# Turning and centring the sums by one matrix in the epilogue of a graph attention kernel

### Which function is being tuned?

```python
score = (Kh[src] * Qh[dst] * (1.0 / np.sqrt(D)) * Ee).sum(-1)
score = jnp.exp(jnp.clip(score, -5.0, 5.0))
msg = Vh[src] * score[..., None]
wV = jax.ops.segment_sum(msg, dst, num_segments=n)      # n = 6250 nodes, H*D = 64 features
...
x = _layernorm(x + wV)        # (h - mean) / sqrt(var + 1e-05) over the 64 features
```

### Which lines change?

The prologue makes a 64 x 64 matrix `center`, the identity less 1/64 everywhere. In the epilogue TensorE multiplies each piece of `acc` by it in place of the transpose, so that a bank in PSUM is turned and centred at once. VectorE's row sums and subtractions go. ScalarE squares out of PSUM; for the banks 0, 2 and 4 it also copies the bank to `c_sb`, from which GpSimd scales. VectorE scales the banks 1, 3, 5 and 6 directly out of PSUM.

```diff
+POOL_SCALES = (0, 2, 4)
...
+        center = sb("center", [F, F], F32)
...
                         dve.wait_ge(ident_set, 1)
+                        dve.tensor_scalar(center[:, :], ident[0:F, 0:F], -1.0 / F, None, ALU.add).then_inc(center_made, 1)
...
-                        mm = pe.transpose(h_of(c)[:, k, :], acc[:, cols_of(c).start + k:NPAD:NT], ident[0:F, 0:F])
-                    mm.then_inc(h_turned, 1)
+                        mm = pe.matmul(h_of(c)[:, k, :], acc[:, cols_of(c).start + k:NPAD:NT], center[:, :],
+                                       start=True, stop=True)
+                    mm.then_inc(h_centered, 1)
...
-                    act.activation(sq_sb[:, c % 2, 0:n, :], c_sb[:, cols_of(c), :], ACT.Square).then_inc(squared, 1)
+                    act.activation(sq_sb[:, c % 2, 0:n, :], h_of(c), ACT.Square).then_inc(squared, 1)
                     if c >= 1:
                         root(c - 1)
+                    if c in POOL_SCALES:
+                        act.copy(c_sb[:, cols_of(c), :], h_of(c)).then_inc(c_kept, 1)
...
-                def sum_rows(c):
-                    dve.wait_ge(h_turned, c + 1)
-                    dve.tensor_reduce(h_sum[:, cols_of(c)], h_of(c), AX_X, ALU.add).then_inc(h_summed, 1)
-
-                def center(c):
-                    dve.wait_ge(h_summed, c + 1)
-                    dve.scalar_tensor_tensor(out=c_sb[:, cols_of(c), :], in0=wide(h_sum, c), scalar=-1.0 / F,
-                                             in1=h_of(c), op0=ALU.mult, op1=ALU.add).then_inc(h_centered, 1)
...
-                sum_rows(0)
-                sum_rows(1)
-                center(0)
-                for c in range(last):
-                    center(c + 1)
-                    if c + 2 <= last:
-                        sum_rows(c + 2)
+                def scale(c):
+                    if c not in POOL_SCALES:
+                        dve.wait_ge(rstd_made, c + 1)
+                        dve.tensor_tensor(y_sb[:, cols_of(c), :], h_of(c), wide(rstd, c), ALU.mult).then_inc(y_scaled, 1)
+
+                for c in range(len(OUT_COLS)):
+                    sum_squares(c)
                     if c >= 1:
                         invert(c - 1)
-                    sum_squares(c)
-                invert(last - 1)
-                sum_squares(last)
+                        scale(c - 1)
                 invert(last)
-
-                dve.wait_ge(rstd_made, last + 1)
-                dve.tensor_tensor(y_sb[:, cols_of(last), :], c_sb[:, cols_of(last), :], wide(rstd, last),
-                                  ALU.mult).then_inc(last_done, 1)
+                scale(last)
...
-                for c in range(last):
+                for n, c in enumerate(POOL_SCALES):
+                    pool.wait_ge(c_kept, n + 1)
                     pool.wait_ge(rstd_made, c + 1)
```

More of the change, by code:

```diff
@@ L239, in gnn_kernel @@
         limits_joined = sem("limits_joined")
+        center_made = sem("center_made")
         h_centered = sem("h_centered")
-        h_turned = sem("h_turned")
-        h_summed = sem("h_summed")
+        c_kept = sem("c_kept")
         squared = sem("squared")
@@ L249, in gnn_kernel @@
         y_done = sem("y_done")
-        last_done = sem("last_done")
+        y_scaled = sem("y_scaled")
         y_stored = sem("y_stored")
@@ L1155, in gnn_kernel @@
         sq_sb = sb("sq_sb", [P, 2, max(OUT_COLS), F], F32)
-        h_sum = sb("h_sum", [P, NT], F32)
         var = sb("var", [P, NT], F32)
@@ L1178, in _ @@
             def _(pe):
+                pe.wait_ge(center_made, 1)
                 for c, n in enumerate(OUT_COLS):
                     for k in range(n):
-                        mm = pe.transpose(h_of(c)[:, k, :], acc[:, cols_of(c).start + k:NPAD:NT], ident[0:F, 0:F])
-                    mm.then_inc(h_turned, 1)
+                        mm = pe.matmul(h_of(c)[:, k, :], acc[:, cols_of(c).start + k:NPAD:NT], center[:, :],
+                                       start=True, stop=True)
+                    mm.then_inc(h_centered, 1)
             @block.scalar
@@ L1250, in _ @@
                 for c in range(len(OUT_COLS)):
-                    if c < last:
-                        sp.wait_ge(y_done, c + 1)
+                    by_pool = sum(k <= c for k in POOL_SCALES)
+                    if c in POOL_SCALES:
+                        sp.wait_ge(y_done, by_pool)
                     else:
-                        sp.wait_ge(last_done, 1)
+                        sp.wait_ge(y_scaled, c + 1 - by_pool)
                     sp.dma_start(out[:, cols_of(c), :], y_sb[:, cols_of(c), :]).then_inc(y_stored, 16)
```

### Where does the old version spend its time?

How to read it: one execution, slowest core, us unless ns; L and a number is a source line. 1 busy time by engine, 2 the same in 40 slices (tenths; PEclk the granted TensorE clock), 3 DMA queues, 4 the chain that set the end, 5 groups by cost and what they waited for, 6 DMA issues and landing times. The chain is left out here.

```text
span 1624.4 us, 57365 instructions
## 1 busy us (share of the span) xinstructions
PE 1568.1 (97%) x18143; PEld 1421.3 (87%) x18143; DVE 1433.0 (88%) x2559; ACT 933.5 (57%) x2871; POOL 1208.5 (74%) x1287
## 2 busy tenths in 40 slices
PE   9799999999999999999999999999999999999983
PEld 8698899899899899899899899899899888888883
DVE  7698999999998998998999899899898889889975
ACT  3655655655655655655555555555555555565562
POOL 7577777777777777777777777777777777777774
PEclk8899999999999999999999999999999999999995
DMA  9755555555555555555555555555555555555542
GB/s 275 177 145 142 142 147 140 142 145 144 140 145 144 141 141 148 140 141 146 143 141 144 145 141 139 148 144 138 147 144 139 143 144 140 142 138 142 146 114 62
DMA packets 197966, 234.28 MB, mean 144 GB/s; under 512 B 96425, under 2 KB 123153, under 8 KB 197873
## 3 DMA queue, kind: packets, MB, share of 16 engines
q1 hardware_dynamic: 156912, 149.69, 33.0%
q0 software_dynamic: 40512, 82.53, 21.9%
q10 hardware_dynamic: 512, 1.71, 0.5%
HBM read 226.34 MB, written 7.40 MB: 144 GB/s over the span
## 5 line engine op out<-in xcount | busy, mean ns | idle before, releaser
L340 POOL DMA_INDIRECT kv<-kv_table,idx x1250 | 1182.3, 946 | 389.8 <-issue 388.0
L901 PE MATMUL xg_bank<-x_hi,src_onehot 128*128 128x448 f32 x2422 | 900.6, 372 | 17.3 <-DVE src_onehot L1041 17.0
L902 PE MATMUL xg_bank<-x_lo,src_onehot 128*128 128x448 f32 x2422 | 880.1, 363 | 0.0
L901 PEld LDWEIGHTS xg_bank<-x_hi,src_onehot 128*128 128x128 f32 x2422 | 455.4, 188 | 60.3 <-issue 17.2
L902 PEld LDWEIGHTS xg_bank<-x_lo,src_onehot 128*128 128x128 f32 x2422 | 455.8, 188 | 28.5
L979 ACT ACTIVATE distance<-iota_w,dst_neg 128x64 f32<-128x64 f32 x1612 | 429.0, 340 | 0.1
L1041 DVE TENSOR_TENSOR src_onehot<-r_row,xg_bank 128x896 fp32r<-128x896 f32 x346 | 372.8, 1077 | 0.0
L1053 DVE SCALAR_TENSOR_TENSOR x_sel<-iota_v,src_block,xg_bank 128x448 f32<-128x448 f32 x346 | 234.8, 679 | 98.9 <-PE turn_sum L912 48.7
L1005 ACT COPY xg_t_sb<-turn_sum 128x128 f32<-128x128 f32 x198 | 52.7, 266 | 445.4 <-PE turn_sum L912 445.4
L1059 DVE TENSOR_REDUCE xg_sb<-x_sel 128x64 f32<-128x448 f32 x346 | 214.5, 620 | 12.0
L863 PE MATMUL edge_ps<-we_sb,attr_sb 64*128 64x64 f32 x3224 | 215.0, 269 | 0.0
(11 more groups left out here) (128 smaller groups left out, 1003.3 us busy)
## 6 DMA issues: line engine op xcount, KB each, us to landing
attr_sb<-attr SPq DMA_DIRECT2D x201, 256.0 KB
dst_row<-dst_rows SPq DMA_DIRECT2D x402, 128.0 KB
kv<-kv_table,idx POOLq DMA_INDIRECT x1250
r_row<-r_table SPq DMA_DIRECT2D x148, 128.0 KB
q_win<-q_table SPq DMA_DIRECT2D x404, 24.0 KB
idx<-src_tab SPq DMA_DIRECT2D x208, 4.0 KB, 1.7
r_row<-r_table SPq DMA_DIRECT2D x50, 64.0 KB
kv_table<-kv_stage SPq DMA_DIRECT2D x7, 448.0 KB, 8.0
```

Source lines behind the costliest of these rows:

```text
L340: pool.indirect_dma_start(out=kv[:, place, t, :], out_offset=None, in_=kv_table, in_offset=bass.IndirectOffsetOnAxis(ap=idx[:, place, t:t ...
L901: pe.matmul(xg, src_onehot[:, parity, u, :], x_hi[:, u, :], start=(u == 0), stop=False)
L902: mm = pe.matmul(xg, src_onehot[:, parity, u, :], x_lo[:, u, :], start=False, stop=(u == U - 1))
```

### How fast was the old version?

| what | before |
|---|---|
| median of three runs (lowest to highest) | 1627.15 us (1626.49 to 1628.0) |
| the profiled execution's own time | 1626.18 us |
| its span | 1624.4 us |
| TensorE busy over the span | 1568.1 us (97%) |
| VectorE busy over the span | 1433.0 us (88%) |
| first instruction of the epilogue on TensorE | 1607.0 us |
| last scaling begins on VectorE | 1621.29 us |
| VectorE busy, 1607 to 1622 us | 12.61 us |
| ScalarE busy, 1607 to 1622 us | 7.47 us |
| GpSimd busy, 1607 to 1622 us | 5.95 us |

### What happened to the run time?

New time over old: 1.0047, so close to no change.

| what | before | after |
|---|---|---|
| median of 10 runs each | 1627.41 us | 1635.11 us |
| the profiled execution's own time | 1626.18 us | 1635.11 us |
| its span | 1624.4 us | 1633.3 us |
| first matmul of the epilogue | 1607.02 us | 1607.01 us |
| end of the last scaling | 1621.83 us | 1631.01 us |

The changed kernel is slower: the ratio of the times is 1.0047, with a 95% interval of 1.0035 to 1.0058, that is 5.7 to 9.4 us. Nine of the ten runs before lie between 1625.57 and 1628.0 us and one is at 1634.84; the ten after lie between 1634.94 and 1636.53. The profiled executions say where the time went. These two reach the epilogue at the same time, to 0.01 us, so between them nothing was lost ahead of it. From there to the end of the last scaling it took 14.81 us before and takes 24.00 us now.

What follows compares the result with a forecast made beforehand. TensorE was to bound the epilogue, done at 1617.4 to 1619.2 us; with 0.2 and 2.7 us behind it the last scaling ends at 1620.3 to 1622.1, against 1621.83. Forecast 1626.5 us, range 1624.3 to 1628.4.

Steps and rivals of the forecast that it cites:

- the 8 us named: Epilogue, VectorE: some 8 us of work left after the change, starting near 1609 and alone done near 1617.
- the spacing of the records of an f32 multiplication: Epilogue, TensorE: 98 records 106 ns or 124 ns apart, done at 1617.4 to 1619.2 us.
- the 10.4 to 12.2 us forecast: Epilogue, TensorE's part: 98 records take 10.4 us at 106 ns or 12.2 us at 124 ns.
- no change clear of the noise: Whole kernel: time within 0.2% of the kernel before, chance 0.85; gain of about 0.6 us.
- the tail of 2.9 us: Epilogue, behind the last bank: about 0.2 us to the first reader, then 2.7 us from square to scaling.
- The forecast's way to slower: Epilogue, TensorE: strided `acc` records 150 ns apart, 14.7 us, kernel 1629.5 us; slower by over 0.2% had chance 0.05.
- The way to a clear gain: Epilogue: higher clock or faster banks, VectorE's 8 us sets the end, 1623.2 us; faster by over 0.2% had chance 0.10.

### Why was the prediction wrong?

**The main cause.** The change put 98 weight loads of 220 ns where 49 of 124 ns had been. An f32 multiplication runs as two records (matmul entries of the trace) here, each with its own load of 128 weight columns, and a load on one half of the rows follows the last one on that half. TensorE's part of the epilogue grew from 6.28 to 21.75 us and became the chain that ends last. Multiplying by the identity in the old kernel, with nothing else changed, lengthened the epilogue by 11.3 us; putting the transposes back into the new one shortened it by 14.5 us and took the kernel to 1622.7 us. With 64 weight columns in place of 128, and 64 partitions written in place of 128, the records were 112 ns apart.

**What held.** VectorE was the limit before, and its busy time fell as forecast, from 12.61 to 7.56 us against the 8 us named (the sums and subtractions that went are 8.6 us by their durations, where the prediction has 8.7). TensorE took its place, with two records per piece, at the lower clock; the epilogue began at the same time. Behind the last bank 2.2 us remained, where 2.9 had been allowed.

**The step that failed** is the size of one term: the spacing of the records of an f32 multiplication, which was 220 ns. The prediction bounded it by 106 ns, from the main loop's edge projection (f32 multiplications with weights of the same shape) late in the trace, and 124 ns, from the transposes, and had TensorE done at 1617.4 to 1619.2 us; it was done at 1628.77 us. Neither row was a row of this case. The edge projection issues its pieces on partitions 0 to 63 and 64 to 127 in turn, and its 106 ns is a mean over pairs that run together: of its eight records two start 5 to 7 ns apart and the next two about 207 ns later. Three ever longer stretches of the timeline of the kernel before show it (start, length, and x for the number of records):

```profile
1598.07 0.42 PE L863 MATMUL edge_ps<-we_sb,attr_sb 64*128 64x64 f32 x2
1598.07 0.64 PE L863 MATMUL edge_ps<-we_sb,attr_sb 64*128 64x64 f32 x4
1598.07 0.85 PE L863 MATMUL edge_ps<-we_sb,attr_sb 64*128 64x64 f32 x6
```

Two records take the 0.42 us of one, and each further pair adds about 0.21 us. When the multiplications of the changed kernel were likewise spread over both halves, TensorE's part fell to 11.73 us, within the 10.4 to 12.2 us forecast, and the kernel took 1628.16 us, a ratio of 1.0000 to the one before; on one half in the same order TensorE's part was 21.74 us. With this one term as forecast, then, the outcome was also the forecast one, no change clear of the noise. The transpose is the other mode, and its one load takes about half as long.

**The row that was there to be read** lies in the prologue of the kernel before. Its q projection multiplies f32 pieces by 64 columns, one after the other on the same rows (all 128), and one stretch of it ran at the lower clock, 0.50. The timeline of the kernel before, PE alone:

```profile
31.74 3.25 PE L533 MATMUL turn_sum<-w_sb,xT_sb 128*128 128x64 f32 x14
34.91 1.01 PE L503 MATMUL edge_ps<-ident,xT_sb 64*128 64x64 f32 x7
```

From 31.74 to 34.91 for 14 records are 226 ns each, the slow first one included; the others are 213 ns apart. With 98 times 213 to 226 ns, 20.9 to 22.1 us, and the tail of 2.9 us that the prediction allowed, the last scaling would have been put at 1630.8 to 1632.0 us; it ended at 1631.01.

**The forecast's way to slower** was a wider spacing, 150 ns, because the columns of `acc` are 196 bytes apart. The spacing did widen, but to 220 ns, and for another reason: with neighbouring columns it was still 214 ns. The 1629.5 us named for 150 ns would be 1629.9 us by the prediction's own terms; 1635.11 us were measured. The way to a clear gain, a clock that rises under the longer run, did not come: the granted clock stayed at 0.50 through 21.75 us of TensorE without a gap. At the upper level (2.4 GHz) the q projection's records were 112 ns apart earlier in the prologue, so by that row the lower clock holds some 10 us of the stream (98 records at 112 in place of 220 ns). No run here raised the clock, so that is an estimate.

**Beside the Trainium skill.** Its page "TensorE: Matmul & The Clock Gate" gives, under "LDWEIGHTS (loading the stationary operand)", a load time of the columns over 1.2 in ns, 107 ns for 128. In this trace the prologue's transposes at the lower clock, with neighbouring columns, are 107 ns apart, but the records of the f32 multiplication 213 to 220 ns, and there are two of them; by the page's figure 98 loads would be 10.5 us, an estimate, and the measured 21.75 us decides. The page "TensorEngine Tiling (Array Packing)" says under "Key Properties" that different tiles can load weights and multiply in parallel; the trace agrees, with two records on different row halves 20 ns apart and 11.73 in place of 21.74 us.

**Still open** is why a load of f32 weights for a multiplication takes about twice that of a transpose. The runs show that it goes by the weight columns, and a row of the kernel before that the type has a part in it: right behind the edge projection, twelve bf16 records of the same shapes, also on both halves in turn and at the same clock, take 0.53 us where its eight f32 records take 1.06 us.

### What carries over to other kernels?

A transpose and an f32 multiplication of the same piece are not one price: here 124 ns against 440 ns a piece, so the work moved from VectorE into the matrix of a transpose had to be paid in weight loads. Price a new matmul from a row with the same type, the same weight columns, the same clock, and the same rows used from one instruction to the next; the mean over pieces that alternate between row halves, 106 ns here, was half the spacing that a single half saw, 213 to 220 ns. Before an engine is relieved, work out when the next one will be done: the new work of the other engines took 5.3 us off the epilogue when the transposes stayed, but only 2.1 us once TensorE needed 15 us more.

### What did the hardware show that had not been expected?

At the lower clock, with 128 f32 weight columns, two records on different halves of the rows start as little as 5 to 25 ns apart, while two on the same half are 220 ns apart, also when they go to two PSUM banks in turn. The columns that the weights are multiplied by do not show in that spacing: in the prologue of the kernel before, at the lower clock, it is 213 ns with 64 columns (the q projection) and with 128 (a later projection of gathered rows). The step of 196 bytes between weight columns costs a multiplication 6 ns of 220; the transposes of the epilogue are 123 to 124 ns apart with it and those of the prologue, with neighbouring columns at the same clock, 107 ns, though these read another tile and no run changed the step alone. A gapless stream of f32 multiplications of 21.75 us ran at a granted clock of 0.50 from end to end.
